# Half of the first normalisations moved to ScalarE, one weight split moved to GpSimd, and the gate's hidden chunks summed before the router's product

**Profiler page.** The page is one execution under the profiler, slowest core; times in us unless marked ns, Lnnn a source line. Parts: engine busy times, 40 slices in busy tenths (PEclk is TensorE's granted clock), DMA queues, the critical chain, the costliest instruction groups (busy, mean ns, idle before and its releaser), DMA issues.

```text
span 187.4 us, 2173 instructions; the slowest of 8 cores (186.1 to 187.4 us)
## 1 busy us (share of the span) xinstructions
PE 179.1 (96%) x828; PEld 147.1 (79%) x828; DVE 118.2 (63%) x218; ACT 68.8 (37%) x116; POOL 51.7 (28%) x43
## 2 busy tenths in 40 slices
PE   6697899999999999999999999999999999999993
PEld 6474587888888888888887888888888888888892
DVE  2468798267221456527876888999542999951251
ACT  4335654334153321223433766754220595000000
POOL 1275743093000000261420356510000199300000
PEclk9999999999999999999999999999999999999999
DMA  6898910000000000049991000391000101021111
GB/s 171 210 322 263 322 66 0 0 0 0 3 0 2 0 0 0 3 186 181 218 250 60 3 0 0 70 321 56 5 0 0 56 0 58 3 112 56 56 56 56
DMA packets 7466, 14.84 MB, mean 79 GB/s; under 512 B 1440, under 2 KB 1952, under 8 KB 7328
## 3 DMA queue, kind: packets, MB, share of 16 engines
q1 hardware_dynamic: 6160, 10.25, 17.4%
q0 software_dynamic: 1152, 4.19, 9.0%
q10 hardware_dynamic: 144, 0.26, 0.4%
HBM read 12.61 MB, written 2.10 MB: 78 GB/s over the span
## 4 chain that ended last, share of the span: by engine, by line
PE 86%; DVE 5%; DMA 4%; SPq 1%; POOL 1%; issue 0%
PE ps L719 58%; PE ps L830 23%; DMA xn<-x 4%; PE ps L790 2%; DVE xn L481 2%; DVE st L470 1%; DVE xnT_lo L459 1%; POOL rstd L303 1%; PE ps L731 1%; PE ps L805 1%; SPq L240 1%; PE ps L798 0%; PE ps L812 0%; SPq L239 0%; DVE xn L612 0%
## 5 line engine op out<-in xcount | busy, mean ns | idle before, releaser
L830 PE MATMUL ps<-V_hi,PT_hi 128*128 128x512 f32 (+1 forms) x72 | 26.6, 370 | 0.0
L830 PE MATMUL ps<-V_hi,PT_lo 128*128 128x512 f32 (+1 forms) x72 | 26.4, 366 | 0.0
L830 PE MATMUL ps<-V_lo,PT_hi 128*128 128x512 f32 (+1 forms) x72 | 26.3, 366 | 0.0
L719 PE MATMUL ps<-yT_hi,xnT_hi 128*128 128x512 f32 x64 | 25.0, 391 | 0.0
L719 PE MATMUL ps<-yT_hi,xnT_lo 128*128 128x512 f32 x64 | 24.9, 389 | 0.0
L719 PE MATMUL ps<-yT_lo,xnT_hi 128*128 128x512 f32 x64 | 24.9, 389 | 0.0
L343 POOL TENSOR_TENSOR total<-total,st_keys 128x512 f32<-128x512 f32 x12 | 18.4, 1533 | 8.5 <-ACT st_keys L406 7.6
L330 POOL DMA_INDIRECT rows<-expert_table,expert x8 | 8.6, 1080 | 43.4 <-DVE expert L555 34.6
L391 ACT ACTIVATE st_keys<-ps 128x512 f32<-128x512 f32 x16 | 9.6, 600 | 26.3 <-PE ps L719 26.3
L459 DVE TENSOR_TENSOR PT_lo<-st_keys,PT_hi 128x512 fp32r<-128x512 f32 x16 | 18.7, 1184 | 0.0
L612 DVE SCALAR_TENSOR_TENSOR xn<-ps,rden,xn 128x512 f32<-128x512 f32 (+1 forms) x9 | 6.2, 688 | 14.6 <-PE ps L830 14.6
(11 more groups left out here) (105 smaller groups left out, 354.2 us busy)
## 6 DMA issues: line engine op xcount, KB each, us to landing
xres<-x SPq DMA_DIRECT2D x1, 2048.0 KB, 11.2
out<-xres SPq DMA_DIRECT2D x7, 256.0 KB, 2.0
xn<-x SPq DMA_DIRECT2D x4, 256.0 KB, 8.3
w1g_raw<-W1g SPq DMA_DIRECT2D x4, 256.0 KB, 8.6
xn<-x SPq DMA_DIRECT2D x1, 1024.0 KB, 11.4
wv_raw<-WvT SPq DMA_DIRECT2D x1, 1024.0 KB, 11.2
wq_raw<-Wq SPq DMA_DIRECT2D x3, 256.0 KB, 6.6
wk_raw<-Wk SPq DMA_DIRECT2D x3, 256.0 KB, 6.8
```

Of the source, the lines that this page charges most:

```text
L719: mm = pe.matmul(dst, stat(a, k), mov(m, k), start=(k == 0 and s == 0), stop=(k == KC - 1 and s == 2))
L830: mm = pe.matmul(dst, PT[n][a][:, c, first:first + P], V[m][:, c, cols], start=(c == 0 and s == 0), stop=(c == NT - 1 and s == 2))
```

**Timings so far.**

| | before |
|---|---|
| median of 3 runs | 189.49 us |
| the profiled execution's own time | 189.23 us |
| its span, slowest core (all cores) | 187.4 us (186.1 to 187.4) |
| PE, DVE, ACT, POOL busy | 96%, 63%, 37%, 28% |
| granted TensorE clock | 0.999 to 1.0 on every core |

**Computes.**

```python
xn = layernorm(x)                                   # over 512 features
q, k, v = xn @ Wq.T, xn @ Wk.T, xn @ Wv.T
s = softmax(q @ k.T / sqrt(512)) @ v
scores = relu(xn @ W1 + b1) @ W2 + b2               # 256 hidden, 16 experts
gate = sigmoid(tanh(xn @ Wg1 + bg1) @ Wg2 + bg2)    # 256 hidden, 1 column
top = argmax(softmax(scores * gate))
out = x + s * silu(xn * expert_scales[top] + expert_biases[top])
```

**Change tried.** ScalarE normalises tiles 1 and 3 as x * rstd + (-mean * rstd), with the shift made by a small VectorE instruction; VectorE keeps tiles 0 and 2. GpSimd, not VectorE, makes the lo part of Wq's last step, ahead of the second pair's rstd. VectorE does tile 0's lo part before it normalises tile 2. ScalarE splits one chunk of W1 (it was two) before tiles 2 and 3's hi parts. The statistics and normalisation of tiles 4 to 7 move one unit later. The two tanh chunks are multiplied by their columns of Wg2 and summed by VectorE in float32, the sum is split once, and its router products use a stationary that is 1 in the gate's column; they come one unit later, and the logits are turned one unit later. Units' banks are released by ScalarE's activation in place of VectorE's lo part.

```diff
-            w2s = sb("w2s", [P, HC, P], F32R, dies)
+            w2s = sb("w2s", [P, HC // 2 + 1, P], F32R, dies)
...
             invert_std(0)
             wk_lo_part(3)
+            pool.tensor_tensor(wq[1][:, 3, :], wq_raw[:, 3, :], wq[0][:, 3, :].bitcast(F32),
+                               ALU.subtract).then_inc(q3_lo, 1)
             invert_std(1)
...
-            pool.wait_ge(h_lo, HC)
-            pool.wait_ge(normed, NT)
+            pool.wait_ge(h_lo, GATE + 1)
+            pool.wait_ge(normed, 2 + NT - TH)
...
                     act.activation(h[:, (r - 1) % 2, :], src, ACT.Relu if c < HC // 2 else ACT.Tanh,
                                    bias=bcol[:, c:c + 1]).then_inc(act_done, 1)
+                    if c == GATE:
+                        return
+                    if c == HC - 1:
+                        act.wait_ge(gate_sum, 2 * n + 2)
+                        split_hi(hs[0][:, (split_rank[u] - 1) % 2, :], h[:, 0, :], h_hi)
+                        return
...
+            def norm_odd(j):
+                t = 2 * j + 1
+                act.wait_ge(shift_ready, j + 1)
+                act.activation(xn[:, t, :], xn[:, t, :], ACT.Identity, bias=shift_by[:, t:t + 1],
+                               scale=rstd[:, 1, t:t + 1]).then_inc(normed_odd, 1)
...
             qk_hi_parts(3)
+            norm_odd(0)
             xt_hi_part(0)
             xt_hi_part(1)
             for c in range(HC):
-                if c == 2:
+                if c == 1:
+                    norm_odd(1)
                     xt_hi_part(2)
                     xt_hi_part(3)
...
+            def norm_even(j):
+                a, b = PAIRS[j]
+                dve.wait_ge(rstd_done, j + 1)
+                dve.scalar_tensor_tensor(out=shift_by[:, a:b], in0=mv[:, a:b, 0], scalar=-1.0, in1=rstd[:, 1, a:b],
+                                         op0=ALU.mult, op1=ALU.mult).then_inc(shift_ready, 1)
+                dve.tensor_scalar(xn[:, a, :], xn[:, a, :], mv[:, a, 0:1], rstd[:, 1, a:a + 1],
+                                  ALU.subtract, ALU.mult).then_inc(normed, 1)
...
-                    dve.wait_ge(h_hi, r)
-                    split_lo(hs[1][:, (r - 1) % 2, :], h[:, (r - 1) % 2, :], hs[0][:, (r - 1) % 2, :], h_lo)
+                    if c == GATE:
+                        dve.wait_ge(act_done, r)
+                        dve.tensor_scalar(h[:, 0, :], h[:, 0, :], w2raw[:, c, E:E + 1], None,
+                                          ALU.mult).then_inc(gate_sum, 1)
+                        return
+                    if c == HC - 1:
+                        dve.wait_ge(act_done, r)
+                        dve.wait_ge(gate_sum, 2 * n + 1)
+                        dve.scalar_tensor_tensor(out=h[:, 0, :], in0=h[:, 1, :], scalar=w2raw[:, c, E:E + 1],
+                                                 in1=h[:, 0, :], op0=ALU.mult, op1=ALU.add).then_inc(gate_sum, 1)
+                    slot, src_slot = (split_rank[u] - 1) % 2, 0 if c == HC - 1 else (r - 1) % 2
+                    dve.wait_ge(h_hi, split_rank[u])
+                    split_lo(hs[1][:, slot, :], h[:, src_slot, :], hs[0][:, slot, :], h_lo)
...
             moments(0)
-            apply_norm(0)
+            norm_even(0)
             moments(1)
-            wq_lo_part(3)
-            apply_norm(1)
-            for t in range(TH):
+            xt_lo_part(0)
+            norm_even(1)
+            for t in range(1, TH):
                 xt_lo_part(t)
...
-            moments(2)
             for u in range(U):
                 unit(u)
...
                 if u == 0:
+                    moments(2)
+                if u == 1:
                     moments(3)
                     apply_norm(2)
-                if u == 1:
+                if u == 2:
                     apply_norm(3)
...
-                    if u == last_h[half] + 1:
+                    if u == last_h[half] + 2:
                         turn_logits(half)
...
                 if u in h_rank:
-                    pe.wait_ge(h_lo, h_rank[u])
+                    pe.wait_ge(act_done, h_rank[u])
...
-                if u and units[u - 1][0] == "h":
+                if u and u - 1 in split_rank and units[u - 1][2] < GATE:
                     w2_products(u - 1)
+                if u - 2 in last_h:
+                    w2_products(u - 2)
```

More of the change, by code:

```diff
@@ L62, in routed_attention_block @@
         ranks[u] = len(ranks) + 1
+    GATE = HC // 2
+    split_rank = {u: units[u][1] * (GATE + 1) + min(units[u][2], GATE) + 1 for u in h_rank if units[u][2] != GATE}
     last_h = [HC - 1, HC + KC + HC - 1]
@@ L121, in routed_attention_block @@
         rden = sb("rden", [P, NT], F32)
+        shift_by = sb("shift_by", [P, TH], F32)
         gt = sb("gt", [P, 3, NT], F32)
@@ L152, in routed_attention_block @@
         wk_loaded = [sem(f"wk_loaded{k}") for k in range(KC)]
+        shift_ready = sem("shift_ready")
+        normed_odd = sem("normed_odd")
+        q3_lo = sem("q3_lo")
         x_loaded = [sem(f"x_loaded{i}") for i in range(TH + 1)]
@@ L191, in routed_attention_block @@
         act_done = sem("act_done")
+        gate_sum = sem("gate_sum")
         h_hi = sem("h_hi")
@@ L309, in _ @@
             wk_lo_part(3)
+            pool.tensor_tensor(wq[1][:, 3, :], wq_raw[:, 3, :], wq[0][:, 3, :].bitcast(F32),
+                               ALU.subtract).then_inc(q3_lo, 1)
             invert_std(1)
-            pool.wait_ge(normed, TH)
+            pool.wait_ge(normed, 2)
+            pool.wait_ge(normed_odd, 2)
             for c in range(HC):
@@ L376, in unit @@
                     r = h_rank[u]
-                    if r > 2:
-                        act.wait_ge(h_lo, r - 2)
+                    freed = n * (GATE + 1) + max(c - 1, 0)
+                    if freed:
+                        act.wait_ge(h_lo, freed)
                     act.activation(h[:, (r - 1) % 2, :], src, ACT.Relu if c < HC // 2 else ACT.Tanh,
                                    bias=bcol[:, c:c + 1]).then_inc(act_done, 1)
+                    if c == GATE:
[4 more added lines that the diff above has]
+                        return
                     act.wait_ge(act_done, r)
-                    split_hi(hs[0][:, (r - 1) % 2, :], h[:, (r - 1) % 2, :], h_hi)
+                    split_hi(hs[0][:, (split_rank[u] - 1) % 2, :], h[:, (r - 1) % 2, :], h_hi)
                 elif kind == "y":
@@ L647, in _ @@
             dve.wait_ge(w2_split, 1)
-            dve.tensor_copy(w2s[:, :, 0:LO], w2raw[:]).then_inc(w2_split, 1)
+            dve.tensor_copy(w2s[:, 0:GATE, 0:LO], w2raw[:, 0:GATE, :]).then_inc(w2_split, 1)
             dve.wait_ge(w2_split, 2)
-            split_lo(w2s[:, :, LO:2 * LO], w2raw[:], w2s[:, :, 0:LO], w2_split)
-            moments(2)
+            split_lo(w2s[:, 0:GATE, LO:2 * LO], w2raw[:, 0:GATE, :], w2s[:, 0:GATE, 0:LO], w2_split)
+            dve.memset(w2s[:, GATE, E:E + 1].bitcast(F32), 1.0).then_inc(w2_split, 1)
             for u in range(U):
@@ L722, in turn_x @@
             def turn_x(t):
-                pe.wait_ge(normed, t + 1)
+                if t >= TH:
+                    pe.wait_ge(normed, t - 1)
+                elif t % 2:
+                    pe.wait_ge(normed_odd, t // 2 + 1)
+                else:
+                    pe.wait_ge(normed, t // 2 + 1)
                 before = [s for s in range(t) if XT_BANKS[s] == XT_BANKS[t]]
@@ L763, in _ @@
                     a_products(k - 1, 0, 1)
-                pe.wait_ge(q_lo, k + 1)
+                if k == KC - 1:
+                    pe.wait_ge(q3_lo, 1)
+                else:
+                    pe.wait_ge(q_lo, k + 1)
                 a_products(k, 1, 0)
@@ L786, in w2_products @@
                 if r == 1:
-                    pe.wait_ge(w2_split, 3)
-                pe.wait_ge(h_lo, r)
+                    pe.wait_ge(w2_split, 4)
+                pe.wait_ge(h_lo, split_rank[u])
                 for part in range(2):
-                    mm = pe.matmul(ps[:, ROUTER_BANKS[half], :], w2s[:, c, :], hs[part][:, (r - 1) % 2, :],
+                    mm = pe.matmul(ps[:, ROUTER_BANKS[half], :], w2s[:, min(c, GATE), :],
+                                   hs[part][:, (split_rank[u] - 1) % 2, :],
                                    start=(c == 0 and part == 0), stop=(c == HC - 1 and part == 1))
```

**Predicted.** It took TensorE's stream of products from unit 0 on, without waits, as the bound. Two router pairs fewer (0.9 us) and an earlier start (0.65 us) sum to 1.55 us, from 189.49 to 187.9 us, range 187.2 to 189.0.

**Effect.** The kernel now needs 0.54% more time.

| | before | after |
|---|---|---|
| median | 189.45 us (22 runs) | 190.56 us (22 runs) |
| ratio, 95% interval | | 1.0054 (1.0028 to 1.0079) |
| span of the slowest core (all cores) | 187.4 us (186.1 to 187.4) | 188.4 us (186.9 to 188.4) |
| unit 0 starts, mean of 8 cores | 21.73 us (21.27 to 22.65) | 21.55 us (20.82 to 22.07) |

The kernel became slower by about 1.0 us (0.5 to 1.5 by the interval); 187.9 us was forecast. Disturbed runs are left out of the ratio.

A forecast was written before the change was run, and what follows sets the result against it.

The forecast's parts named there:

- Time is won only by products taken out of that stream or by starting it earlier: From unit 0 on TensorE waits for nothing the profile shows; the change does a little of both, 1.55 us in sum.
- Two pairs of router products less, 0.9 us: Tanh chunks need one router pair per half instead of two; at 0.45 us a pair, 0.9 us off the end.
- The start 0.65 us earlier: Before unit 0, the path through tile 3's lo part ends at 21.9 to 22.0 us instead of 22.6 us.
- VectorE is rid of tile 1 (half of 1.98 us): Before unit 0, VectorE makes one normalisation fewer, so the second pair's statistics are ready near 17.2 us.
- GpSimd holds the second rstd until 18.65 us: Before unit 0, GpSimd's Wq part ends at 17.57 us and the power takes 1.07 us more.
- Table loads as the way to slower: ScalarE's scaled, biased function needs another table at 1.28 us a change; two before unit 0 cost 2.5 us, giving 190.5 us.

**Why the prediction was wrong.**

The forecast was 187.9 us, 1.55 us less than before; the kernel took 190.56 us, ratio 1.0054 to before. The main cause is one that the sum did not hold: TensorE's pitch, the time from the start of one product to the start of the next, rose by 2.8% in 32 of the 40 units, because a new tile changed the distance in SBUF between the products' operands.

- **"Time is won only by products taken out of that stream or by starting it earlier."** This is the step that failed. It took the time of a product as fixed. The new 16-byte tile for the shifts sits in SBUF between the tiles of xnT (the turned, normalised x) and those of A, w1g (W1's parts) and yT, and moves the latter by 32 bytes. The units' products with one operand on either side went from 0.2267 to 0.2331 us each. The units h, y and scores are 32 units of 12 products: 384 x 0.0064 = 2.5 us. With 32 bytes taken out of an unused pad, so that the old addresses came back and no instruction differed, the changed kernel took 187.88 us (ratio to before 0.9895, 0.9857 to 0.9933), and 187.88 + 2.5 = 190.4 us is what the change as made took within 0.2 us. With 32 bytes of pad added to the kernel before and nothing else, it took 192.64 us (ratio to before 1.0143, 1.0085 to 1.0200). So the distance makes the loss, and the old distance takes it away.
- **Two pairs of router products less, 0.9 us.** Right as far as the runs tell. At the addresses of before, the kernel with the early part alone (ScalarE's normalisations, GpSimd's Wq part, the later statistics) took 188.80 us and the one with the summed tanh chunks as well 187.88 us, 0.9 us less, though the intervals of their ratios overlap. VectorE's extra work and the later product made TensorE wait nowhere in the units.
- **The start 0.65 us earlier.** Near in size, partly by other ways. The early part alone, at the old addresses, took 188.80 us against 189.57 us. In the profiled execution of the whole change at the addresses of before, unit 0 began at 21.06 us in the mean of the 8 cores, against 21.73 us before, but in that of the change as made at 21.55 us: one execution's starts carry the arrival of loads. On its slowest core the step that set the start was not in the forecast: ScalarE's normalisation of tile 3 stood behind a hi part of W1 that had waited 0.90 us for its load. A part of the gain was not in the sum either: the first pair of router products takes 0.47 us of the chain after, where it took 0.70 us before. Before, VectorE made the statistics of tiles 4 and 5 (26.00 to 27.6 us) ahead of the lo part that this pair needs; it makes them behind it after.
- **"VectorE is rid of tile 1 (half of 1.98 us)."** Mis-sized. The one normalisation left took 1.61 us beside GpSimd's 1.30 us, where the next one, with GpSimd idle, took 0.54 us. The Trainium skill ("SBUF — State Buffer", section "SBUF: two separate sides") says that VectorE's faster modes and GpSimd share a pair of ports under an exclusive lock, which goes to whichever starts first. The trace agrees that the two hinder each other, with 1.61 us beside GpSimd and 0.54 us without. It does not show that the first one wins: VectorE is recorded from 14.27 us and GpSimd from 14.30 us, and it was VectorE that took long. So taking one of two such instructions away saved about 0.4 us of 1.98 and not 1.0.
- **GpSimd holds the second rstd until 18.65 us.** The time is near, 18.28 us, but the holder was wrong. GpSimd ended its Wq part at 17.01 us and then idled 0.57 us for VectorE's variance, so VectorE, whose normalisation was mis-sized above, held the rstd. That the power then began at 17.58 us, where the forecast had it at 17.57 us, is luck. It took 0.70 us and not the 1.07 us it had beside VectorE's Wq part.
- **Table loads as the way to slower.** Did not occur: one load of 1.28 us before and one after. That this case was priced at 190.5 us, close to the 190.56 us measured, is chance. The forecast looked for the loss in an instruction; it lay in an allocation.

Why the distance matters is not shown. The Trainium skill ("TensorE: Matmul & The Clock Gate", section "Back-to-back issue gap") says of a stream of weight loads and matmuls that "the per-MM spacing is set by *both* ops". The trace has the weight load of the next product going on beside the running one (a load from 22.18 to 22.37 us beside a product from 22.07 to 22.57 us). So two reads of SBUF at the two addresses may meet; a conflict between them would explain that the distance counts and not the start, but that is a guess, and no run tests it. The Trainium skill ("SBUF — State Buffer", section "Operand start alignment") lets a float32 operand start at any multiple of 4 bytes, and calls this legality and not speed: all the layouts run, and with 32 or 64 bytes more between the operands these units are 2.8% slower.

**What to carry to other kernels.**

A new tile, however small, moves what is allocated behind it; where TensorE is busy all the time, print the addresses of both operands of its products before and after, and put small tiles where they part no such pair, or give the bytes back from a pad. When a change slows a stage that it does not touch, divide the chain's pieces by their counts first: a pitch that changed on every core, with the granted clock as before and no idle time, points at the products themselves and not at a wait. Judge a change at equal addresses, or a gain of 1% (ratio 0.9895) is read as a loss of 0.5% (ratio 1.0054).

**What was not expected of the hardware.**

- The pitch of back-to-back 512-column float32r products depends on the distance in SBUF of their operands' tiles: 0.2267 us at the distances of before, 0.2331 us at 32 or 64 bytes more, and 0.2267 us again with everything moved together by 32 bytes.
- It shows as busy time and not as a wait: the share of TensorE stays at 96%, and the granted clock at 1.00 in the page's core.
